# Softmax attention of an audio tower: heads in strips of 32 channels, scores turned so that no probability is transposed, and denominators from GpSimd's sums

## The diff under test

Heads of even number and of odd number are kept in two copies of queries and keys, each with the other parity zeroed, so that a strip of 32 channels holds one live head. Scores are computed twice. The first time ("max") they are queries by keys, four strips in four banks, and one VectorE instruction takes four maxima. These maxima are turned by six small transposes ("shift") and added to a spare channel of the queries whose key is 1. The second time ("exp") the scores are keys by queries, already shifted; ScalarE takes the exponential of two strips and two key tiles (372 x 2 columns) at once, and its result feeds the product with the values as it is. The denominators are products with a block of ones, of single key tiles or of the sum of two key tiles that GpSimd makes; ScalarE forms their reciprocals by a logarithm and an exponential. The 72 transposes of a sequence, their copies to SBUF, the masked queries and the row sums are gone. The first norm uses the mean and a subtraction by VectorE, and the centring behind the output projection is folded into its weights. One list orders all parts on all engines, written out without a loop. The cut diff:

```diff
+        def key_tiles(u):
+            d = u % 3
+            return ((d, 0), (d, 1)) if d < 2 else ((0, 2), (1, 2))
+        def in_tile(j):
+            return min(P, T - j * P)
+        def ex_of(u, r0, r1):
+            a = (u % 3 * STRIPS + r0) * 2 * HQ
+            return s_buf("ex", u // 3, 2)[:, a:a + (r1 - r0) * 2 * HQ]
+        def softmax_parts():
+            for n in range(-2, SEQ + 2):
+                yield from there_only(
+                    ("exp", n, 0, 0), ("pv", n - 1, 5, 0), ("turn", n - 2), ("max", n + 1, 1), ("exp", n, 0, 1),
+                    ("pv", n - 1, 5, 1), ("mean", n + 2),
+                    ("exp", n, 1, 0), ("heads", n - 1, 1), ("max", n + 1, 2), ("exp", n, 1, 1), ("pv", n, 0, 0),
+                    ("var", n + 2), ("pv", n, 0, 1),
+                    ("exp", n, 2, 0), ("wo", n - 1), ("pv", n, 1, 0), ("x1", n + 2), ("max", n + 1, 3), ("exp", n, 2, 1),
+                    ("pv", n, 1, 1), ("square", n - 1),
+                    ("exp", n, 3, 0), ("keys", n + 2), ("pv", n, 2, 0), ("max", n + 1, 4), ("exp", n, 3, 1),
+                    ("pv", n, 2, 1), ("queries", n + 2),
+                    ("exp", n, 4, 0), ("heads", n, 0), ("var5", n - 1), ("max", n + 1, 5), ("exp", n, 4, 1),
+                    ("pv", n, 3, 0), ("values", n + 1), ("pv", n, 3, 1),
+                    ("shift", n + 1), ("exp", n, 5, 0), ("norm5", n - 1), ("pv", n, 4, 0), ("exp", n, 5, 1),
+                    ("max", n + 2, 0), ("pv", n, 4, 1))
+                if n == 5:
+                    yield "place", 0
+        def there_only(*parts):
+            return [p for p in parts if 0 <= p[1] < SEQ]
...
+            for n in range(SEQ):
+                for i, u in enumerate((0, 1, 3, 4)):
+                    if n == SEQ - 1:
+                        pool.wait_ge(sem("slots"), 1)
+                        for j in range(3 * i, 3 * i + 3):
+                            send_row(N0, j, j)
+                    both = ex_of(u, 0, STRIPS).rearrange("p (r x q) -> p r x q", r=STRIPS, x=2)
+                    done = n * GROUPS + u
+                    pool.wait_ge(sem("exp"), 2 * done + 2)
+                    if done >= 3:
+                        pool.wait_ge(sem("pv"), done - 2)
+                    nc.gpsimd.tensor_tensor(s_buf("ex2", u % 3, 2).rearrange("p (r q) -> p r q", r=STRIPS),
+                                            both[:, :, 0, :], both[:, :, 1, :], ALU.add).then_inc(sem("ex_sums"), 1)
...
+            def score_groups(what, n, u, h):
+                if what == "max":
+                    qt, par = u // 2, u % 2
+                    if u > 0:
+                        pe.wait_ge(sem("maxes"), n * GROUPS + u)
+                    else:
+                        if n > 0:
+                            pe.wait_ge(sem("shifted"), n)
+                        for name in ("keys_even", "keys_odd", "queries_even", "queries_odd"):
+                            pe.wait_ge(sem(name), n + 1)
+                    q, k, m = of_pair("q", n)[:, par, :], of_pair("k", n)[:, par, :], in_tile(qt)
+                    for r in range(STRIPS):
+                        last = project(ps[r][0:m, 0:T], q[strip(r), qt * P:qt * P + m], k[strip(r), 0:T])
+                    last.then_inc(sem("scores"), 1)
+                else:
+                    done = (n * GROUPS + u) * 2 + h
+                    if (u, h) == (0, 0):
+                        pe.wait_ge(sem("shifted"), n + 1)
+                    if done > 0:
+                        pe.wait_ge(sem("exp"), done)
+                    a = HALVES[u // 3]
+                    for x, (par, j) in enumerate(key_tiles(u)):
+                        q, k, m = of_pair("q", n)[:, par, :], of_pair("k", n)[:, par, :], in_tile(j)
+                        for i in range(2):
+                            r = 2 * h + i
+                            last = project(ps[4 + i][0:m, x * HQ:(x + 1) * HQ], k[strip(r), j * P:j * P + m],
+                                           q[strip(r), a:a + HQ])
+                    last.then_inc(sem("key_scores"), 1)
+            def weighted(n, u, x):
+                par, j = key_tiles(u)[x]
+                m = in_tile(j)
+                if x == 0:
+                    pe.wait_ge(sem("exp"), (n * GROUPS + u) * 2 + 2)
...
-                    project(ps[u % 3][:, 0:T], s_buf(l, "qm")[:, h * TP + qt * P:h * TP + (qt + 1) * P],
-                            s_buf(l, "k")[:, 0:T]).then_inc(sem("scores"), 1)
-                there, n2, l2, u2 = earlier(n, l, u, 2)
-                if there:
-                    pe.wait_ge(sem("exp"), n2 * UNITS + u2 + 1)
-                    if u2 >= 2 or not isinstance(n2, int) or n2 > 0:
-                        pe.wait_ge(sem(f"probT{u2 % 2}"), n2 * (UNITS // 2) + u2 // 2)
+                        pe.wait_ge(sem("values"), n + 1)
+                    if u % 3 == 0 and (n, u) != (0, 0):
+                        pe.wait_ge(sem("head_log"), 2 * n + u // 3)
+                        pe.wait_ge(sem("heads"), 2 * n + u // 3)
+                for r in range(STRIPS):
+                    v = (j * HEADS + 2 * r + par) * ROW
+                    mm(ps[6][strip(r), 0:HQ], vz_of(n)[0:m, v:v + ROW], ex_of(u, r, r + 1)[0:m, x * HQ:(x + 1) * HQ],
+                       start=(u % 3 == 0 and x == 0), stop=(u % 3 == 2 and x == 1), skip_group_check=True)
+                if u % 3 < 2 and x == 0:
+                    return
+                if u % 3 < 2:
+                    pe.wait_ge(sem("ex_sums"), (n * 2 + u // 3) * 2 + u % 3 + 1)
+                for r in range(STRIPS):
+                    rhs = s_buf("ex2", par, 2)[:, r * HQ:(r + 1) * HQ] if u % 3 < 2 else \
+                        ex_of(u, r, r + 1)[0:m, x * HQ:(x + 1) * HQ]
+                    last = mm(ps[6][strip(r), HQ:2 * HQ], K("pair_ones")[0:m, par * ROW:(par + 1) * ROW],
+                              rhs, start=False, stop=(u % 3 == 2 and x == 1), skip_group_check=True)
+                if x == 1:
+                    last.then_inc(sem("pv"), 1)
...
-                        last = nc.tensor.transpose(ps[3 + u2 % 2][:, j * P:(j + 1) * P], big[:, a:a + P], K("ident"))
...
-                        for r in range(4):
-                            v4 = u3 - 3 + r
-                            a, v = pt + (v4 % 8) * TP + j * P, (j * HEADS + head(v4)) * ROW
-                            last = mm(ps[5][r * ROW:(r + 1) * ROW, qt * P:(qt + 1) * P], s_buf(l3, "vz")[:, v:v + ROW],
-                                      big[:, a:a + P], start=(u3 % HEADS == 3 and j == 0),
-                                      stop=(u3 % HEADS == 7 and j == TILES - 1), skip_group_check=True)
...
+                elif what == "shift":
+                    pe.wait_ge(sem("maxes"), (n + 1) * GROUPS)
                     for par in range(2):
-                        pe.wait_ge(sem(f"probT{par}"), n3 * (UNITS // 2) + u3 // 2 + 1)
-                    if u3 == 3:
-                        pe.wait_ge(sem("values"), n3 + 1)
-                        pe.wait_ge(sem("heads"), n3 + 1)
+                        for qt in range(TILES):
+                            m = in_tile(qt)
+                            last = nc.tensor.transpose(ps[par][:, qt * P:qt * P + m],
+                                                       s_buf("nm", 2 * qt + par, 2 * TILES)[0:m, :],
+                                                       K("ident")[0:m, 0:m])
+                    last.then_inc(sem("max_turned"), 1)
...
+                if what == "exp":
+                    u, h = at
+                    m = in_tile(key_tiles(u)[1][1])
+                    act.wait_ge(sem("key_scores"), (n * GROUPS + u) * 2 + h + 1)
+                    if n > 0:
+                        act.wait_ge(sem("pv"), (n - 1) * GROUPS + u + 1)
+                        if u % 3 < 2:
+                            act.wait_ge(sem("ex_sums"), ((n - 1) * 2 + u // 3) * 2 + u % 3 + 1)
+                    go(ex_of(u, 2 * h, 2 * h + 2)[0:m, :].rearrange("p (r c) -> p r c", r=2),
+                       psum[0:m, 4 * 512:6 * 512].rearrange("p (r c) -> p r c", r=2)[:, :, 0:2 * HQ], ACT.Exp,
+                       scale=HD ** -0.5).then_inc(sem("exp"), 1)
...
+                elif what == "heads":
+                    done = 2 * n + at[0]
+                    act.wait_ge(sem("pv"), n * GROUPS + 3 * at[0] + 3)
+                    if done > 0:
+                        act.wait_ge(sem("heads"), done)
+                    go(s_buf("rec"), ps[6][:, HQ:2 * HQ], ACT.Ln).then_inc(sem("head_log"), 1)
+                    act.wait_ge(sem("head_log"), done + 1)
+                    go(s_buf("rec"), s_buf("rec"), ACT.Exp, scale=-1.0).then_inc(sem("head_rec"), 1)
...
-                    go(big[:, pa + u % 4 * TP:pa + u % 4 * TP + T], ps[u % 3][:, 0:T], ACT.Exp,
-                       bias=big[:, nm + u % 8:nm + u % 8 + 1],
-                       accum_out=s_buf(l, "rowsum")[:, u // HEADS * HEADS + head(u):][:, 0:1]).then_inc(sem("exp"), 1)
...
```

(155 more changed lines are left out.)

284 lines of the change are left out of this document (118 added, 166 removed).

## What the kernel has to compute

```python
def _L0_ffn_ref(x, ln1_g, ln1_b, Wq, bq, Wk, bk, Wv, bv, Wo, bo, gate_W, gate_b, W1, b1, W2, b2):
    # x: 8 sequences of 371 positions and 128 channels; H = 8 heads of HD = 16 channels; float32
    q = (x @ Wq + bq).reshape(b, s, H, HD)
    k = (x @ Wk + bk).reshape(b, s, H, HD)
    v = (x @ Wv + bv).reshape(b, s, H, HD)
    scores = jnp.einsum('bqhd,bkhd->bhqk', q, k) / jnp.sqrt(jnp.float32(HD))
    attn = jax.nn.softmax(scores, axis=-1)
    o = jnp.einsum('bhqk,bkhd->bqhd', attn, v).reshape(b, s, d) @ Wo + bo
    h = _layernorm(x + o, ln1_g, ln1_b)
    # then gate, argmax, and the routed expert of each position
```

## Baseline

| what | value |
|---|---|
| time, median of 3 (lowest to highest) | 1508.18 us (1506.38 to 1511.67) |
| the profiled execution's own time | 1512.31 us |
| its span in the trace | 1510.5 us |
| PE busy | 1285.6 us (85%) |
| DVE busy | 833.8 us (55%) |
| ACT busy | 689.3 us (46%) |
| POOL busy | 295.2 us (20%) |
| first to last exponential of the softmax attention | 311.6 to 615.6 us |
| chain that ended last | PE 69%, DVE 15%, ACT 5%, issue 5%, POOL 3% |

### Its profile

The page is one execution under the profiler, slowest core; times in us unless marked ns, Lnnn a source line. Parts: engine busy times, 40 slices in busy tenths (PEclk is TensorE's granted clock), DMA queues, the critical chain, the costliest instruction groups (busy, mean ns, idle before and its releaser), DMA issues.

```text
span 1510.5 us, 32681 instructions
## 1 busy us (share of the span) xinstructions
PE 1285.6 (85%) x12240; PEld 828.5 (55%) x12241; DVE 833.8 (55%) x1788; ACT 689.3 (46%) x1440; POOL 295.2 (20%) x310
## 2 busy tenths in 40 slices
PE   5789797689999999699968988888898886999992
PEld 3455464356666666357635555545555554666661
DVE  3786876345555565434455656646665644333335
ACT  3454453356666666334333545444454542333330
POOL 1220202021101114022051212111133414203206
PEclk9899998889999999789968999989999997999995
DMA  6000000120000000012140000000001001112203
GB/s 248 17 1 1 0 1 0 64 118 2 2 0 0 1 1 22 17 54 61 51 188 2 18 6 14 18 17 2 18 6 36 12 12 48 58 42 66 59 28 90
DMA packets 38053, 52.92 MB, mean 35 GB/s; under 512 B 4368, under 2 KB 32016, under 8 KB 36528
## 3 DMA queue, kind: packets, MB, share of 16 engines
q1 hardware_dynamic: 33328, 41.82, 8.2%
q0 software_dynamic: 4608, 9.45, 2.2%
HBM read 33.98 MB, written 17.27 MB: 34 GB/s over the span
## 4 chain that ended last, share of the span: by engine, by line
PE 69%; DVE 15%; ACT 5%; issue 5%; POOL 3%; DMA 1%; SPq 0%; DVEq 0%; POOLq 0%; ACTq 0%
PE ps L654 36%; PE ps L951 6%; PE ps L826 4%; PE ps L941 3%; PE ps L1119 3%; PE ps L842 3%; PE ps L998 2%; POOL big L587 2%; DVE big L1908 2%; PE ps L1116 2%; PE ps L755 1%; DVE big L1929 1%; DVE big L1926 1%; PE ps L752 1%; PE ps L738 1%
## 5 line engine op out<-in xcount | busy, mean ns | idle before, releaser
L654 PE MATMUL ps<-big 16*64 16x64 f32 (+4 forms) x3840 | 377.5, 295 | 20.7 <-DVE big L1699 6.5
L654 PE MATMUL ps<-big,cst 128*128 128x376 f32 (+3 forms) x416 | 169.4, 531 | 60.0 <-ACT big L1168 20.2
L654 PEld LDWEIGHTS ps<-big 16*64 16x64 f32 (+2 forms) x3840 | 163.2, 145 | 96.0 <-issue 83.1
L1238 ACT ACTIVATE big<-ps,big 128x371 f32<-128x371 f32 x192 | 109.5, 572 | 106.1 <-DVE big L1528 106.1
L1528 DVE TENSOR_REDUCE big<-ps 128x1 f32<-128x371 f32 x192 | 104.2, 543 | 68.5 <-PE ps L654 67.7
L654 PEld LDWEIGHTS ps<-big,cst 128*128 128x128 f32 x416 | 76.7, 208 | 119.1 <-issue 36.4
L587 POOL DMA_INDIRECT big<-slot_y,slot_no x72 | 68.2, 947 | 256.9 <-DMA slot_y<-big 236.1
L654 PE MATMUL ps<-big,lay 128*128 128x376 f32 x256 | 102.5, 538 | 12.4 <-DVE big L1929 7.4
L1908 DVE TENSOR_TENSOR big<-ps,cst 128x768 f32<-128x768 f32 x64 | 58.3, 954 | 98.3 <-PE ps L654 98.3
L951 PE MATMUL ps<-big 128*128 x832 | 110.5, 276 | 2.3 <-DVE big L1718 1.0
L826 PEld LDWEIGHTS ps<-cst,big 128*128 128x128 f32 x576 | 74.2, 143 | 63.5 <-issue 31.6
(11 more groups left out here) (215 smaller groups left out, 2245.0 us busy)
## 6 DMA issues: line engine op xcount, KB each, us to landing
big<-slot_x SPq DMA_DIRECT2D x26, 256.0 KB
slot_y<-big SPq DMA_DIRECT2D x26, 256.0 KB, 2.3
lay<-in_lay SPq DMA_DIRECT2D x8, 581.0 KB, 3.6
slot_x<-h_all SPq DMA_DIRECT2D x4, 1024.0 KB, 13.3
big<-in_w SPq DMA_DIRECT2D x2, 2048.0 KB, 10.5
big<-in_xcol SPq DMA_DIRECT2D x8, 289.8 KB
big<-in_b SPq DMA_DIRECT2D x1, 2048.0 KB, 17.1
big<-in_wa SPq DMA_DIRECT2D x1, 2048.0 KB, 7.3
```

What stands on the lines that cost most here:

```text
L654: return mm(out, w, x, start=True, stop=True)
L1238: go(big[:, pa + u % 4 * TP:pa + u % 4 * TP + T], ps[u % 3][:, 0:T], ACT.Exp, bias=big[:, nm + u % 8:nm + u % 8 + 1], accum_out=s_buf(l, " ...
```

## On the chip

New time over old: 0.9748, so faster.

The changed kernel takes 1470.24 us (median of 4, 1469.84 to 1474.39) against 1509.43 us for the kernel before on the same chip: a ratio of 0.9748, 95% interval 0.9722 to 0.9774. That is 39 us faster, where some 56 us were forecast (1508 to 1452 us). The profiled spans are 1510.5 and 1468.7 us, 41.8 us apart.

What follows compares the result with a forecast made beforehand. TensorE was taken to bound the softmax attention, before and after. From 1508 us, 72 us saved over eight sequences and 15 us given back in the opening gave 1451 us; predicted 1452 us, range 1425 to 1488.

Steps and rivals of the forecast that it cites:

- TensorE bounds the stage: Softmax attention, middle sequence before the change: TensorE busy for 36.27 of 38 us, VectorE 21.77 and ScalarE 24.75 us.
- ScalarE and VectorE would drop to 17 to 18 us a sequence: Softmax attention: with exponentials of 744 columns and four maxima at once, both engines drop out as limits.
- 72 us saved in the sequences: Softmax attention: 29 us a sequence against 38, over eight sequences.
- 15 us given back before them: Start of softmax attention: the first sequence's maxima and shift run with nothing beside them, about 15 us.
- The risk that the prediction named: Softmax attention: gaps drop the clock or one-bank handshakes don't overlap; 40 us a sequence, 1539 us; slower given 0.06.
- TensorE's work in a sequence, 25 us: Softmax attention: TensorE has some 25 us after scores, transposes and value products are replaced, with about 5.5 us of projections.
- overlap factor of 3.2: Strip products on TensorE: twelve of 128 columns cost 0.79 us where the score rate would give 2.6 us.
- 9.5 us of value products: Softmax attention: the old value products that the change takes off TensorE in a sequence, 9.5 us.
- 5.5 us of projections: Softmax attention: projections in TensorE's new sequence total, about 5.5 us of some 25 us.
- The allowance for exchanges: Softmax attention: exponential scores wait for the last exponential on one pair of banks, twelve times a sequence; 4 us allowed.
- The end of the stage: End of softmax attention: stays near 37 us.

## Afterwards

### Why the kernel became faster, and by less than forecast

**The main cause.** TensorE set the pace of the softmax attention before, and it does so after. In a middle sequence it was busy for 36.3 of 38 us, and now for 29.6 of 31.5 us. Heads in 32-row strips make one pass of the array do four maxima products or, over two banks, two exponential-score products at once, and scores with keys on the partitions need no transpose of probabilities. The stretch from the first exponential to the end of the units fell from 304.6 to 247.4 us, 57.2 us, and that is more than the whole gain of 39 us, because the opening gave 25.0 us back. That TensorE still limits is shown by three runs. Eight more small products of another shape, 2.22 us of TensorE work a sequence, lengthened it by 2.10 us. Denominators without GpSimd's sums, 1.26 us more work, lengthened it by 0.94 us. Making all twelve exponentials of scores end some 0.24 us later lengthened it by 0.74 us, not 2.8 us. No run took back the strips or the transposes alone; by the rates of the rows an estimated 7.9 us a sequence went with the transposes, and the scores, though computed twice, take 11.2 us in place of 14.9 us.

**What bounds the stage, and the direction: right.** The prediction said that TensorE bounds the stage, before and after, and that ScalarE and VectorE would drop to 17 to 18 us a sequence. They are at 15.5 and 16.4 us. The forecast range of 1425 to 1488 us holds 1470 us, but in part because errors cancel. The forecast was 72 us saved in the sequences and 15 us given back before them. Measured in the profiles were 57.2 us saved and 25.0 us given back, and 5.1 and 4.8 us less behind them, where no change was forecast. The risk that the prediction named, idle gaps that drop the granted clock, did not show in the middle sequences (granted clock 1.00).

**The step that failed first: TensorE's work in a sequence, 25 us.** The measured busy time is 29.6 us. The prediction priced four-strip groups by an overlap factor of 3.2, read from twelve products of 128 columns that take 0.79 us in place of 2.6 us, and gave the two-strip groups and the full products no extra cost. In fact strips overlap fully: four products of 371 columns in four row strips cost 0.62 us, as one does. What is missing is a price at each change of the array's tile shape. The trace of the kernel before already shows it, around each group of value products in column strips (chain of waits; L654 scores, L826 transposes, L842 value products):

```profile
418.28 0.41 PE ps L826 x3
418.69 0.79 PE ps L842 x24
419.48 0.84 PE ps L654 x2
420.32 0.33 PE ps L826 x3
420.65 0.62 PE ps L654 x2
```

The score product behind the group takes 0.84 us where 0.62 us is its rate, the transposes ahead of it 0.41 us in place of 0.33, and the group 0.79 us where full overlap would give an estimated 0.64 us. So two changes of shape cost an estimated 0.4 us there, and the factor 3.2 is full overlap with a part of this price in it. The changed order goes between full products, 32-row strips and 32-column strips 32 times a sequence, counted in the timeline; the order before did so 12 times. Sixty-four extra products of two columns cost 0.04 us each where they kept the shape of their neighbours and 0.26 us each where they did not, so the two changes, from column strips to a small tile of 32 rows and back, cost 0.22 us. Moving the value projection so that two changes fell away, with the same work, shortened a sequence by 0.29 us.

At the rates of undisturbed rows and with full overlap the products of a middle sequence come to an estimated 23.3 us: 3.7 us of maxima scores, 7.4 of exponential scores, 6.2 of value and ones products, 6.0 of projections, norms and transposes. The remaining 6.3 of the 29.6 us are 0.20 us for each of 32 changes. The timeline gives nearly as much: 12 runs of column strips with 0.14 us on top and 20 other runs with 0.20 us are an estimated 5.7 us. The experiments, at 0.11 and 0.15 us a change, would account for 3.5 to 4.6 us; the price of each kind of change was not measured by itself. The prediction's terms add up to 25.4 us. They had 2.6 us of the 6.3 us in the factor of 3.2 and were 0.5 us short in the projections, which leaves the 4.2 us that were missed. The Trainium skill says in TensorEngine Tiling (Array Packing), section Key Properties, that changing the tiling mode, and not just the tile, drains the engine. The 0.22 us of the measured pair agrees with that.

The prediction also took 9.5 us of value products off the sequence before, but the trace has six groups of 0.79 us in it, 4.7 us. The sum of 25 us does not use this term. But 36.3 us less 14.9, 7.9 and 4.7 us leaves 8.8 us where the prediction had 5.5 us of projections, and this gap of 3 us was a sign of the missing price.

**The allowance for exchanges: too large.** The prediction allowed 4 us a sequence for waits between scores and exponentials on the single pair of banks. TensorE's gaps are 1.9 us, of which the trace puts 0.8 us on the exponential and 0.8 us on VectorE's part of the queries. The two errors partly cancel, which is luck: 31.5 us a sequence against 29, or 52 us saved over eight such sequences in place of 72. It came to 57.2 us mainly since the last two sequences are shorter.

**The opening: sized too small.** The prediction gave back 15 us before the first exponential; it was 25 us (17.0 to 42.0 us from the end of the padding). The step that it named, the first sequence's maxima and their transposes and addition with nothing beside them, takes 23.1 us in place of 15 us. It runs at a granted clock of 0.50, so a group of four maxima products takes 1.66 us, an estimated 0.8 us at full clock, and six of them alternate with reductions of 1.72 us. Yet cutting these pairs to 64 keys shortened the opening by only 4.8 us, since the second sequence's norm and projections are woven into the same stretch: it then took 16.2 us, where the six full pairs had taken 20.6 us. The opening costs the longer of two chains, at half clock, and shortening one of them alone uncovers the other.

**The last sequence, not thought of.** It has no maxima left to compute, so it should be shorter. The one before it, with no norm or projections of later sequences beside it, took 27.2 us in place of 31.5 us. In the profiled execution the last one took 30.8 us at a mean granted clock of 0.67, with 0.50 over 566 to 578 us; ahead of the fall TensorE had been busy for 5.31 of 6.51 us. In the run with the shorter opening the same records took 22.5 us at full clock. That is 8.3 us in favour of the run with the shorter opening, but in all that follows it took 6.0 us more (890.4 against 884.4 us). TensorE had been busy for a like share at the start of that run's last sequence (4.28 of 5.21 us), and there the clock stayed. Over the profiled executions of the changed kernel and its six variants the last sequence took from 22.5 us at a granted clock of 1.00 to 34.1 us at 0.61 (the latter with the extra products of another shape). Why the clock was kept in one run and not in the others was not settled.

**The end of the stage.** The prediction took it as unchanged at 37 us; it shrank by 5.1 us, and no run asked why. The stages behind it took 4.8 us less with the same code; 4.5 us of this lie in the linear layers (425.5 to 421.0 us, both at a granted clock of 0.95), and the cause stays open. Most of it is scatter: from the end of the units to the end of the program the six variants, with the same code there, took 888.1 to 890.4 us, against 884.4 us in the changed kernel's profile and 894.3 us in the kernel before.

**GpSimd's sums.** Adding two key tiles on GpSimd ahead of the denominators' products saves 0.94 us in a middle sequence, at 6.0 us of GpSimd's otherwise idle time. In the time of the whole program no difference was resolved (ratio 0.9751 without them, 0.9748 with them).

### What to carry to other kernels

Count the changes of tile shape in TensorE's order and price each at 0.11 to 0.22 us, as this case measured it for float32 at full clock, before giving strips their full overlap; then keep groups of one shape together, which here was worth 0.29 us for moving one line. Read the busy time and the length of a middle stretch at full clock beside the time of the program: effects of 0.3 us a sequence were plain there and drowned in the total, where the clock of a single sequence moves 8 us. When work is divided over a rolling order, follow the opening as a chain of its own, at the clock that the trace shows there, and look for the next chain under it. Before a delay is put in as a test, read from the trace how late the delayed instruction really ends: here a copy of 0.36 us delayed it by 0.24 us.

### What the runs showed of the hardware

- Products in row strips of 32 or column strips of 32 overlap without loss inside a run of one shape: four of 371 columns in 0.62 us, four of 186 columns in 0.31 us, at full clock. The extra was 0.14 to 0.23 us for each uninterrupted run of one shape.
- A product of two columns in the shape of its neighbours costs 0.04 us; between neighbours of another shape 0.26 us.
- A score product of 371 columns took 0.62 us behind products of its own shape and 0.84 us behind column strips, in the kernel before too.
- VectorE's reduction of 1484 columns over four banks took 1.70 us and ScalarE's exponential of 744 columns over two banks 0.79 us, so that doubling the columns of an exponential added only 0.22 us to 0.57 us.
- An exponential on ScalarE started 0.27 us after the start of a copy of 0.36 us ahead of it: short ScalarE instructions in a row overlap.
